# Summing the squares of Wo's norm, tiles 2 and 3, on DVE and inside W1

**Profile.** One profiled execution on the slowest core, in us unless ns is written; L12 is line 12 of the kernel. 1 busy time (PEld: TensorE's weight loads), 2 busy tenths in 40 slices (PEclk: granted clock), 3 DMA queues, 4 the chain that ended last, 5 costly groups with the idle time before them and its releaser, 6 DMA issues.

```text
span 6749.5 us, 82654 instructions; the slowest of 8 cores (6732.8 to 6749.5 us)
## 1 busy us (share of the span) xinstructions
PE 6219.1 (92%) x28416; PEld 2739.4 (41%) x28416; DVE 2557.7 (38%) x3569; ACT 3069.3 (45%) x4284; POOL 953.8 (14%) x1700
## 2 busy tenths in 40 slices
PE   2999999999999999999999999999999999878877
PEld 0444444444444434444444444444444444433322
DVE  4453166125612462335431651156124623331112
ACT  4663267245734374436632672357244745422200
POOL 0012211121122102210121011211221011100000
PEclk7999999999999999999999999999999999997776
DMA  5457844885488627964687458854786255609998
GB/s 121 63 88 119 125 69 70 125 125 81 62 122 125 96 47 118 134 102 63 99 121 119 69 76 125 123 80 64 120 126 91 46 85 85 128 18 316 319 320 278
DMA packets 270548, 786.87 MB, mean 117 GB/s; under 512 B 33728, under 2 KB 33856, under 8 KB 263616
## 3 DMA queue, kind: packets, MB, share of 16 engines
q0 software_dynamic: 201216, 545.37, 53.8%
q1 hardware_dynamic: 68928, 236.21, 10.9%
HBM read 1316.22 MB, written 211.81 MB: 226 GB/s over the span
## 4 chain that ended last, share of the span: by engine, by line
PE 76%; DVE 7%; ACT 6%; DMA 6%; issue 4%; SPq 0%; ACTq 0%; another core or an unknown queue 0%; DVEq 0%
PE pb L336 76%; DMA h<-ewb 6%; DVE stream L1080 1%; DVE stream L1076 1%; DVE stream L1192 1%; ACT h L860 1%; ACT yb L915 1%; ACT sq L784 1%; ACT L800 1%; ACT L915 0%; SPq L526 0%; ACT h L863 0%; DVE h L1118 0%; DVE h L1161 0%; ACT rstd L800 0%
## 5 line engine op out<-in xcount | busy, mean ns | idle before, releaser
L336 PE MATMUL pb<-xb,ring 128*128 128x512 bf16 x14336 | 3143.7, 381 | 101.8 <-ACT h L893 53.6
L336 PE MATMUL pb<-h,ring 128*128 128x512 bf16 (+1 forms) x11264 | 2439.4, 391 | 78.0 <-DMA h<-ewb 56.1
L336 PEld LDWEIGHTS pb<-xb,ring 128*128 128x128 bf16 x14336 | 1404.2, 98 | 1830.7 <-issue 171.2
L336 PEld LDWEIGHTS pb<-h,ring 128*128 128x128 bf16 (+1 forms) x11264 | 1072.0, 101 | 1433.1 <-issue 226.3
L541 POOL DMA_DIRECT2D ring<-wblk x1312 | 766.9, 590 | 4882.2 <-PE pb L336 4801.8
L1192 DVE TENSOR_TENSOR stream<-stream,yb 128x1024 f32<-128x1024 f32 x256 | 313.2, 1224 | 2615.2 <-ACT yb L915 2615.2
L906 ACT ACTIVATE h<-pb,bias 128x512 bf16<-128x512 f32 x1024 | 698.9, 685 | 734.4 <-PE pb L336 733.3
L915 ACT ACTIVATE yb<-pb,bias 128x512 f32<-128x512 f32 x512 | 346.7, 684 | 1334.8 <-PE pb L336 1331.9
L817 ACT ACTIVATE xb<-stream,bias 128x512 bf16<-128x512 f32 x480 | 385.2, 809 | 93.0 <-DVE stream L1080 93.0
L1080 DVE TENSOR_TENSOR stream<-stream,mrstd 128x2048 f32<-128x2048 f32 x136 | 311.0, 2287 | 5.3
L1076 DVE TENSOR_TENSOR stream<-stream,rstd 128x2048 f32<-128x2048 f32 x136 | 310.4, 2283 | 0.0
(11 more groups left out here) (113 smaller groups left out, 2844.7 us busy)
## 6 DMA issues: line engine op xcount, KB each, us to landing
ring<-wblk POOLq DMA_DIRECT2D x1312, 256.0 KB, 7.2
ewb<-ewblk POOLq DMA_DIRECT2D x384, 512.0 KB, 9.8
h<-ewb SPq DMA_DIRECT2D x384, 512.0 KB, 9.5
stream<-ximg SPq DMA_DIRECT2D x4, 2048.0 KB, 66.7
y<-stream SPq DMA_DIRECT2D x4, 2048.0 KB, 16.4
xb<-ximg SPq DMA_DIRECT2D x3, 2048.0 KB, 14.6
h<-seimg SPq DMA_DIRECT2D x1, 4096.0 KB, 20.4
seb<-h SPq DMA_DIRECT2D x1, 2048.0 KB, 19.3
```

The costliest lines, as they stand in the source:

```text
L336: return te.matmul(out, w, x, start=start, stop=stop, skip_group_check=True)
```

**Timings so far.**

| | before |
|---|---|
| time, median of 3 runs | 6745.16 us (6744.58 to 7638.14) |
| profiled execution | 6751.0 us; slowest core's span 6749.5 us |
| PE busy | 6219.1 us, 92% |
| DVE, ACT, POOL busy | 2557.7, 3069.3, 953.8 us |
| chain that ended last | PE 76%, DVE 7%, ACT 6%, DMA 6%, issue 4% |
| ACT: gelu in W1 (h), square of a pair, xb | 685, 1051, 809 ns each |
| DVE: residual sum of a pair, one apply | 1224, 2287 ns each |
| DVE: addition of squares (sq) in W2's norm | 1217 ns each |

**Reference program.**

```python
Q  = elu1(x @ Wq[i] + bq[i]);  Kf = elu1(x @ Wk[i] + bk[i]);  V = x @ Wv[i] + bv[i]
KV = sum(Kf * V, axis=1);  sumK = sum(Kf, axis=1)
att = Q * KV / (Q * sumK + 1e-06)
y = gelu(att @ Wo[i] + bo[i])                  # 1024 x 1024
x = layer_norm(y + x, ln1_s[i], ln1_b[i])      # n = 2i + 1, the norm that is changed
h = gelu(x @ W1[i] + b1[i])                    # 1024 x 4096
h = gelu(h @ W2[i] + b2[i])                    # 4096 x 1024
x = layer_norm(h + x, ln2_s[i], ln2_b[i])      # n = 2i + 2
```

**Patch.** The norm after Wo is, for tiles 2 and 3, handled as W2's norm is: ACT squares the pairs, DVE adds squares and values over the chunks, and PE sums each over the partitions with one matmul. The squares of these tiles are moved from the Wo stage to units 2 to 8 (tile 2) and 12 to 18 (tile 3) of W1 of tiles 0 and 1; additions, sums and rows follow after them. The value sums over chunks (`dve_sum`) stay beside the residual sum in Wo. The numbering of the additions is adapted, and the two halves of SQ alternate by that number. Tiles 0 and 1 of Wo's norm are unchanged.

```diff
@@ -158,14 +158,16 @@
                   4 * LAST + 9: 4 * LAST + 8})
 
 
-def summed(n):
-
-    return 0 < n < 2 * NSUB and n % 2 == 0
+def summed(n, t):
+
+    return 0 < n < 2 * NSUB and (n % 2 == 0 or t >= 2)
 
 
 def add_no(n, t, p):
 
-    return 12 * (n // 2 - 1) + 6 * (t // 2) + 2 * (p - 1) + t % 2
+    if n % 2:
+        return 18 * (n // 2) + 3 * (t - 2) + p - 1
+    return 18 * (n // 2 - 1) + 6 + 6 * (t // 2) + 2 * (p - 1) + t % 2
 
 
 def xs_no(n, t, p):
@@ -194,15 +196,19 @@
     for _t in range(NT):
         for _p in range(4):
             _end = AT[(_kind, _i, 2 * _p + 1, _t)]
-            SQUARES.setdefault(_end + (_kind == "o"), []).append((_n, _t, _p))
-            if summed(_n):
+            if _kind == "o" and _t >= 2:
+
+                _end = AT[("f", _i, 0, 0)] + 10 * _t - 18 + 2 * _p
+            SQUARES.setdefault(_end + (_kind == "o" and _t < 2), []).append((_n, _t, _p))
+            if summed(_n, _t):
                 ADDS.setdefault(_end + 1, []).append((_n, _t, _p))
                 if _p == 3:
                     STATS.setdefault(later(_end + 1, 24), []).append((_n, _t, _p))
+                    _sums = later(_end + 1, 24)
             else:
                 STATS.setdefault(later(_end, 24), []).append((_n, _t, _p))
         if _n < LAST or _t < 2:
-            _prev = max(_prev + 8, later(AT[(_kind, _i, 7, _t)] + summed(_n), 24))
+            _prev = max(_prev + 8, _sums if summed(_n, _t) else later(AT[(_kind, _i, 7, _t)], 24))
             ROWS[_prev] = (_n, _t)
 for _table in (SQUARES, STATS, ADDS):
     for _list in _table.values():
@@ -545,7 +551,7 @@
 
 
         def pe_stats(te, n, t, p):
-            if summed(n):
+            if summed(n, t):
                 r = tile_no(n, t)
                 te.wait_ge(v_xp, 4 * r + 4)
                 te.wait_ge(v_row, 2 * BANK_TILE[r] + 2)
@@ -767,15 +773,15 @@
                 ac.wait_ge(v_x0, 8 * t + 2 * p + 2)
             elif n > 0:
                 ac.wait_ge(v_r, residual_no(n, t, p) + 1)
-            if summed(n):
+            if summed(n, t):
                 if p == 0:
                     ac.activation(sums(t, 1), quarters(tile_of(n, t, 0, 2)), AF.Square).then_inc(a_sqp, 1)
                     return
-                if p == 1:
-                    ac.wait_ge(p_stat, 4 * tile_no(n, 0))
+                if p == 1 and t == 2 * (n % 2):
+                    ac.wait_ge(p_stat, 4 * tile_no(n, 2 * (n % 2)))
                 if add_no(n, t, p) >= 2:
                     ac.wait_ge(v_ss, add_no(n, t, p) - 1)
-                ac.activation(two(SQ, t % 2), tile_of(n, t, 2 * p, 2 * p + 2), AF.Square).then_inc(a_sqp, 1)
+                ac.activation(two(SQ, add_no(n, t, p) % 2), tile_of(n, t, 2 * p, 2 * p + 2), AF.Square).then_inc(a_sqp, 1)
                 return
             if (n, t) == (LAST + 1, 2):
                 ac.wait_ge(v_x0, 24)
@@ -785,7 +791,7 @@
 
         def act_mean2(ac, n, t):
             r = tile_no(n, t)
-            ac.wait_ge(p_stat, 4 * r + 4 if summed(n) else pair_no(n, t, 3) + 1)
+            ac.wait_ge(p_stat, 4 * r + 4 if summed(n, t) else pair_no(n, t, 3) + 1)
             if r > 0:
                 ac.wait_ge(v_app, 4 * r)
             ac.activation(R[:], mean_bank(t)[:, 0:T], AF.Square).then_inc(a_row, 1)
@@ -1034,9 +1040,11 @@
                 return
             k = add_no(n, t, p)
             ve.wait_ge(a_sqp, pair_no(n, t, p) + 1)
-            if k >= 2:
+            if n % 2 and p > 1:
+                ve.wait_ge(v_ss, k)
+            elif k >= 2:
                 ve.wait_ge(v_ss, k - 1)
-            ve.tensor_tensor(sums(t, 1), sums(t, 1), quarters(two(SQ, t % 2)), ALU.add).then_inc(v_ss, 1)
+            ve.tensor_tensor(sums(t, 1), sums(t, 1), quarters(two(SQ, k % 2)), ALU.add).then_inc(v_ss, 1)
             if p == 3:
                 ve.wait_ge(v_xs, xs_no(n, t, 3) + 1)
                 ve.wait_ge(v_ss, k + 1)
```

**After the run.** The kernel now needs 0.72% less time.

The changed kernel is faster by 0.7%. Executions in which the cores of one die run at a lower clock are left out of every comparison here, and where such an execution was profiled (one experiment, the summing alone) its lines are of a core on the other die. The changed kernel took 6697.36 and 6695.16 us, those of the kernel before 6743.92 to 6745.16 us; the ratio is 0.9928, 95% interval 0.99 to 0.9957. So about 49 us are gained, 6.1 us for each of the eight layers.

The account below looks back on a forecast made before the run. PE, busy 92% of the span, was taken as the bound. Gains of 8.1 + 4.5 + 4.3 = 16.9 us a layer, less what comes back, left 10.7, 86 over eight, taken as 77: 6668 us, 8 in 10 between 6632 and 6715.

Parts of the forecast that it names:

- The two long waits in Wo: Second sums of tiles 2 and 3: PE waits 4.48 and 3.62 us for ACT's late squares; removing them gains 8.1 us a layer.
- 20 sum matmuls a layer: Wo norm, tiles 2 and 3: 4 of 24 sum matmuls stay; the 20 removed are worth 4.3 us a layer.
- The clock, 4.5 us a layer: Around both Wo waits the granted clock is 0.85 over 35 us; about 5 us lost, 4.5 counted as gain.
- What comes back: New PE waits a layer: 1.7 us for yb and 1.5 us from DVE in Wo, 3 us in W1.
- The wait in W1: In W1, ACT also gets two rows, eight squares and sixteen xb; PE waits 3 us at the second row.
- DVE's value sums in the second half of Wo: DVE sums six chunks of 1.22 us beside its other work, some 33 us against 27.7 us of matmuls: 1.5 us counted.
- tile 1's row 1.7 us: In Wo, tile 1's row still holds up ACT, so PE meets ACT's late yb after four banks: 1.7 us.
- The way to a slower kernel: Two W1 rows each stop PE 8 us with half clock, DVE stops Wo as long: 6780 us; slower by over 2%: 0.02.

**Why the prediction was right in kind and too hopeful in size.**

The forecast was 6668 us, 77 us less than before; measured were 6695 to 6697 us, 49 us less. The main cause of the gain is the place: taking tiles 2 and 3's squares and sums out of Wo and into W1. With the place alone changed the kernel took 6670 to 6680 us, 70 us less than before, with 45.5 us less idle time of PE and 34.4 us less busy time for the same matmuls on four cores; with the way of summing alone changed it took 6803 to 6810 us, 62 us more. The full change lies between, since the sums on DVE give back part of what the place brings.

- **The two long waits in Wo (8.1 us a layer), at the second sums of tiles 2 and 3, caused by squares queued on ACT behind the row of tile 0 or 1.** Right in the cause, with the rows misread: in the kernel before they are the rows of tiles 1 and 2. The change takes tile 2's row out of Wo along with its sums, and leaves tile 1's there. PE no longer waits for a square of tiles 2 or 3 in Wo; behind tile 1's row it now waits 1.93 us for yb instead of 4.48 us for a square.
- **20 sum matmuls a layer, 4.3 us.** Right: 160 matmuls are gone, 34.5 us.
- **The clock, 4.5 us a layer, 36 us.** Right in kind. Of the 60.7 us by which PE's busy time falls (mean of the four cores with complete traces), 26 us are left after the matmuls, 3.3 us a layer. The granted clock in the second half of Wo rose from 0.85 to 1.00, but after a new wait in W1 it is 0.88 over 28 us, where 2.4 us are lost in layer 1. With the place alone changed, and so without that wait, the same 28416 matmuls took 34.4 us less, close to the 36.
- **What comes back, 6.2 us a layer.** This is the step that failed. PE's idle time did not fall; on the four cores it went from 527.9 to 533.9 us. In layer 1 the new waits are 8.64 us: 1.93, 0.62, 1.55 and 1.17 us in Wo's second half (3.2 were forecast there) and 3.37 us in W1 (3 were forecast). The wait of 1.17 us for xb was not forecast, nor was the lower clock behind the wait in W1. Over all eight layers PE waits 24.7 us more for DVE's sums, 32.2 us more for yb and 9.2 us for xb, against 60.5 us less for squares (core 7 of the changed kernel, core 2 of the one before).
- **The wait in W1: 3 us at the second row, because ACT is full there.** The size was right by luck, the engine was wrong. PE waits for DVE's summed values of tile 3. Their chain begins with tile 2's row: DVE stands 3.62 us until ACT has the mean squared and 2.46 us until Exp is done, and then three applies of 2.29 us and the additions stand in one queue before the sums. With tile 3's sums three units later the waits for DVE's sums fell from 55.0 to 30.7 us (30.3 us before the change), but those for ACT's gelu rose from 3.5 to 18.5 us, and the kernel took 6677 to 6683 us: the full ACT was the next thing behind, not the first.
- **DVE's value sums in the second half of Wo would cost 1.5 us a layer, tile 1's row 1.7 us.** Right in both causes, and a little low: with the value sums moved to W1 and tile 3's sums three units later, 0.62 and 1.55 us of waiting in Wo went, while 1.92 us behind the row of tile 1 stayed. The whole gain was lost again in W1, where a wait of 3.09 us for a gelu appeared.
- **The way to a slower kernel, rows in W1 stopping PE for 8 us each.** Did not happen; the longest new wait is 3.4 us.

The balance, per layer: 8.1 us of waits replaced by about 8.9 (6.0 us more over eight layers), 4.3 us of matmuls saved, 3.3 us of clock. That is 6.8 us, the 54.7 us of the four cores divided by eight; the slowest core of the timed runs gained 49 us. The forecast's sum was 10.7 us a layer: of the 3.9 us too many, 2.7 are waits that came back and 1.2 are clock. The forecast then took 77 us for the 86 of its sum, without a reason of its own; that it came that much nearer is luck.

The clock's two levels show in the spacing of the matmuls: 16 in 3.45 us at full rate, and eight in 3.41 us (1119.13 to 1122.54 us of the kernel before) after a wait, so 0.216 and 0.426 us for one. The Trainium skill, page "TensorE: Matmul & The Clock Gate", section "Wait — 56ns, not 53.3ns?", gives 215.7 ns at 2.4 GHz and 426.7 ns at 1.2 GHz for 512 columns; the trace agrees.

**What to carry to other kernels.**

Split a change in two before paying for it: here the place gave 70 us, the way of summing took 62 us when done in the old place, and in the new place the sums on DVE, with their value part left in Wo, made the kernel some 21 us slower than matmuls for them (6696 us for 6675, the middle of two runs each), although they save 34.5 us of the busiest engine. When PE works through one list with others a few buffers behind, relieving one engine in a stretch can let PE run up to the next, as it did here, so ask for each engine what it must do in that stretch at the new, shorter length (the second half of Wo: DVE 26.3 us of work in 30 us after, 28.4 in 36 before; ACT 21.9 in 30 after, 31.8 in 36 before). Count the lower clock behind each wait with the wait, both when it goes and when it comes.

**What was not expected of the hardware.**

- A wait's cost depends on whether the clock falls after it. In the changed kernel the granted clock stayed at 1.00 through waits of 1.93, 0.62, 1.55 and 1.17 us within 20 us; behind one of 3.37 us, after 38 us without any, it was 0.88 over 28 us. A changed kernel can gain from the clock (26 us here) with the same idle time.
- A change of table on ACT cost the load and nothing beside it: in the kernel before a load begins at 1090.33 us, 0.03 us after xb ends, takes 1.28 us, and Ln begins at 1091.62 us. Behind no load of that trace is ACT idle for 0.1 us. The Trainium skill, page "ScalarE: Activation LUTs", section "What ACT_TABLE_LOAD costs", has 1283 ns for the load, as measured here, and 1380 ns more for a drain, which no row of this case shows; the measurement decides.
